# Two batches' bias additions on VectorE, the output norm one step later, two stack splits ahead of a sum

## The chip, the cores and the metric

The kernel runs on one core of a Trainium2 chip. The metric is the device time of one execution, in microseconds. Before the change it is 670.51 us, the median of three runs (668.83 to 671.59).

## What is computed

Eight sequences of 256 tokens, each a vector of 128, pass through one block: x + attention(norm(x)) + experts(norm(x)). The attention has 16 heads of 64 with a causal mask, and its attention matrix also serves as the adjacency of a two-layer graph network on the values. The experts are one shared network and eight routed ones, of which each token takes its two best.

```python
attn = softmax(where(causal_mask, mask_value, q @ k.T))
out = attn @ v
adj = clip(attn + eye(n), 0, 1)
deg = adj.sum(-1)
feats = v
for l in range(2):
    h = feats @ gnn_w[l] + gnn_b[l]
    h = (adj @ h) / deg
    feats = gelu(h + feats)
out = out + (feats @ lin_w + lin_b)
x + layer_norm(out @ Wo, gamma_out) + ffn
...
gates = sigmoid(xf @ Wg)
vals, idx = top_k(gates, 2)
out = (shared + routed) / 3
```

## The kernel before

Everything is in fp32; where TensorE takes rounded operands, a value is split in an upper and a lower half (the `_hi` and `_lo` tiles), the upper one copied by ScalarE and the lower one subtracted by VectorE. The eight sequences are eight passes, called batches: `first`, `second`, `third`, four times `mid`, `last`. In each, the 16 heads go in 8 pairs, one pair a step s of the loop `for s in range(PAIRS)`; the heads' work is then finished in two halves of 8 heads (`hf`), and a tail turns the summed values into stacks of two heads for the output product.

The order of the work is written out by hand for each engine. TensorE follows the list that `product_jobs` makes: each job takes the next of the 8 PSUM banks, and so waits until the job eight places ahead of it in the list has been read (`free_bank`, table `READ_BY`). The other engines have a function `batch(b)` each. All of them meet in semaphores: `need(engine, b, name, count)`.

The parts that matter here, with the lines of the kernel before:

- `set_diagonal` (L1019, VectorE, COPY_PREDICATED) sets the diagonal of a pair's matrix after its exponentials; TensorE then turns it (`turn`, L1459), ScalarE copies it into `et` (L770), and TensorE forms `layer1` (L1463 to L1465).
- `bias_v` (L676) and `bias_f1` (L684) add a bias row to 128x1024 values, once for each half of the heads, and `weigh_values` (L693, L695, L698) forms the attention output of a half in three instructions. All of them are GpSimd's. `scale_layer1` (L1040, L1042, VectorE) adds the biased values; ScalarE's `gelu1` (L813) follows. `scale_weigh2` (L1198) and `sum_layer2` (L1205) do the same for the second layer and `gelu2` (L827) follows. A `stack` job (L1502) needs `gelu2` and `values_out` (the end of `weigh_values`) of its half: stacks 0 to 3 the first half, 4 to 7 the second. `copy_stack` (L839) and `split_stack` (L1011) empty it, and `out` (L1389 to L1391) multiplies it.
- Output norm: the sum of a batch is copied by ScalarE (L907, `y_copied`), turned by TensorE as the job `out_turn` (L1521) in step 0 of the next batch, and normed by VectorE in `finish_stats` (L934 to L940) and `finish_norm` (L944). Between them GpSimd's `finish` takes a power (L621); after them it does two more instructions (L624, L627). `result_done` lets SyncE store the result (L421, `leave_result`).
- Expert blocks: 39 blocks of 128 rows, 7 in `third` and 8 in each `mid`: `bturn`, `bup`, `bdown` on TensorE, `block_hidden` (L1159, L1162) and `copy_by` (L1169) on VectorE. In `third` SyncE first stores a result (`leave_result`), then waits for the scatter, then loads the first four blocks (L430 to L433).
- Scatter and gather: GpSimd issues 32 indirect DMAs that put rows in expert order: 22 in `second` ahead of the value work, 6 at its end and 4 at the start of `third`. In `last` it issues 26 gathers ahead of the value work and 6 at its end; VectorE's `combine` (L1187) adds the gathered rows to the results, sequence by sequence: `combine(0)` in step 7, `combine(1)` after the first `sum_layer2`, the others in the tail.

## Time and profile before

| | |
|---|---|
| runs of the kernel before | 671.59, 668.83, 670.51 us |
| profiled execution, own time | 667.94 us |
| its span | 665.9 us |
| busy share PE, DVE, ACT, POOL | 83%, 72%, 65%, 45% |
| mean granted clock of TensorE | 0.955 |
| period of a mid batch | 74.7 us |

The profile is of one execution. PE is TensorE, PEld its weight loads, DVE VectorE, ACT ScalarE, POOL GpSimd, SPq SyncE's queue. A row of the timeline gives start and duration in us, engine, line, operation, output and inputs, and in brackets the idle time of the engine just ahead of it with what ended that. The period is the distance between two of GpSimd's powers (L621), 351.19, 425.89, 500.60 us.

### The profile page before, as it was taken

Reading aid. Unit: us, or ns where it says so; the run is one execution under the profiler, and the core shown is the slowest. Engines: PE = TensorE matmul, PEld = TensorE weight load, DVE = VectorE, ACT = ScalarE, POOL = GpSimd, SP = SyncE. Lnnn points to the kernel's source line nnn. Section 1 sums busy time; section 2 is a strip of 40 time slices with the busy share of each in tenths; the row PEclk is TensorE's granted clock in tenths of the full one; section 3 lists DMA queues with packets and bytes.
Section 4 is the critical chain, followed back from the end, with each engine's and each line's share of the span. In section 5 each row is a group of like instructions: output and inputs, shape, how many; then the busy total and the mean of one; then the engine's idle time right before and its main releaser. Section 6 shows DMA issues by size and latency. Waiting matters only on the chain.

```text
span 665.9 us, 13886 instructions
## 1 busy us (share of the span) xinstructions
PE 555.8 (83%) x4578; PEld 499.7 (75%) x4578; DVE 479.0 (72%) x1518; ACT 434.0 (65%) x1248; POOL 298.6 (45%) x205
## 2 busy tenths in 40 slices
PE   4789787982895989999899989999899989994662
PEld 3578676772785978898888978898888978884562
DVE  4799977754673678767777678768777678762995
ACT  3577655781574865687559865787559865795331
POOL 4624751479742355114521345114521345278781
PEclk9899888995997999999999999999999999999777
DMA  8300000110004122213040222213040220031011
GB/s 241 148 9 2 0 2 1 40 51 14 1 25 127 50 68 71 62 42 92 17 115 9 73 68 71 61 42 92 17 116 11 75 65 12 15 107 47 9 36 44
DMA packets 47541, 35.78 MB, mean 54 GB/s; under 512 B 5872, under 2 KB 45168, under 8 KB 47216
## 3 DMA queue, kind: packets, MB, share of 16 engines
q1 hardware_dynamic: 45136, 30.18, 15.5%
q0 software_dynamic: 2048, 4.20, 2.2%
q8 instruction: 38, 0.62, 0.4%
q10 hardware_dynamic: 288, 0.52, 0.2%
q14 instruction: 31, 0.25, 0.1%
HBM read 25.71 MB, written 9.18 MB: 52 GB/s over the span
## 4 chain that ended last, share of the span: by engine, by line
PE 47%; DVE 22%; issue 11%; POOL 9%; ACT 7%; DMA 1%; SPq 1%; POOLq 0%; DVEq 0%; ACTq 0%
PE psum L1389 5%; PE psum L1420 4%; PE psum L1487 4%; POOL rows L639 4%; POOL xs L632 4%; PE psum L1391 3%; PE psum L1390 3%; PE psum L1495 3%; PE psum L1459 3%; PE psum L1502 3%; ACT work L765 3%; PE psum L1463 3%; DVE h L1205 2%; PE psum L1426 2%; PE psum L1465 2%
## 5 line engine op out<-in xcount | busy, mean ns | idle before, releaser
L765 ACT ACTIVATE work<-work,negmax 128x128 f32<-128x128 f32 (+1 forms) x256 | 114.6, 455 | 28.1 <-DVE negmax L999 28.0
L1019 DVE COPY_PREDICATED work<-ident,D 128x512 f32<-128x512 uint32 x64 | 66.0, 1032 | 29.2 <-issue 29.0
L1459 PE MATMUL psum<-ident,work 128*128 128x128 f32 x384 | 54.3, 279 | 24.3 <-DVE work L1019 24.3
L676 POOL TENSOR_TENSOR h<-vh,b_row 128x1024 f32<-128x1024 f32 x16 | 37.4, 2342 | 79.6 <-ACT vh L775 79.5
L1459 PEld LDWEIGHTS psum<-ident,work 128*128 128x128 f32 x384 | 45.6, 145 | 26.2 <-issue 24.9
L1463 PE MATMUL psum<-vh,et 128*128 128x130 f32 x256 | 53.7, 292 | 12.2 <-ACT vh L775 10.0
L684 POOL TENSOR_TENSOR h<-f,b_row 128x1024 f32<-128x1024 f32 x16 | 40.0, 2501 | 51.2 <-ACT f L813 51.2
L770 ACT COPY et<-psum 128x384 f32<-128x384 f32 x128 | 56.2, 500 | 10.1 <-PE psum L1459 10.0
L693 POOL TENSOR_TENSOR vh<-vh,mx 128x1024 f32<-128x1024 f32 x16 | 39.6, 2474 | 50.9 <-DVE mx L1034 50.9
L1011 DVE TENSOR_TENSOR of_t_lo<-psum,of_t_hi 128x512 fp32r<-128x512 f32 x64 | 43.4, 688 | 23.7 <-ACT of_t_hi L839 23.1
L839 ACT CAST of_t_hi<-psum 128x512 fp32r<-128x512 f32 x64 | 36.7, 588 | 34.6 <-PE psum L1502 34.6
L1463 PEld LDWEIGHTS psum<-vh,et 128*128 128x128 f32 x256 | 40.6, 198 | 17.8 <-issue 14.9
L996 DVE CUSTOM_DVE_ANT_0 work<-psum,mask 128x256 f32<-128x256 f32 x128 | 53.7, 419 | 0.0
L1389 PE MATMUL psum<-of_t_hi,o_w_lo 128*128 128x256 f32 x128 | 41.9, 327 | 11.8 <-DVE of_t_lo L1011 11.8
L1464 PE MATMUL psum<-vh,et 128*128 128x130 f32 x256 | 51.4, 284 | 0.0
L1465 PE MATMUL psum<-vh,et 128*128 128x130 f32 x256 | 51.3, 283 | 0.0
L621 POOL TENSOR_TENSOR rstd<-var_eps,minus_half 128x2 f32<-128x2 f32 x8 | 5.7, 713 | 100.3 <-DVE var_eps L940 100.3
L765 ACT ACTIVATION_READ_ACCUMULATOR work<-work,negmax 128x1 f32 x256 | 50.6, 198 | 0.0
L775 ACT COPY vh<-psum 128x512 f32<-128x512 f32 x64 | 37.9, 593 | 18.3 <-PE psum L1391 18.3
L782 ACT COPY l<-psum 128x260 f32<-128x260 f32 x128 | 42.3, 379 | 9.0 <-PE psum L1465 9.0
L1006 DVE TENSOR_TENSOR qk_lo<-psum,qk_hi 128x384 fp32r<-128x384 f32 x64 | 35.3, 553 | 17.5 <-ACT qk_hi L757 16.9
L1487 PE MATMUL psum<-et,f 128*64 128x256 f32 x256 | 43.1, 399 | 4.5 <-ACT f L813 4.5
(230 smaller groups left out, 1851.2 us busy)
## 6 DMA issues: line engine op xcount, KB each, us to landing
blk<-in_L_ffn_We SPq DMA_DIRECT2D x117, 128.0 KB, 2.2
xb<-xs SPq DMA_DIRECT2D x39, 64.0 KB, 1.8
ys_rows<-yb SPq DMA_DIRECT2D x39, 64.0 KB, 1.6
xs<-f SPq DMA_DIRECT2D x2, 1024.0 KB, 7.0
x_in<-in_L_attn_x SPq DMA_DIRECT2D x8, 128.0 KB, 2.3
res<-yx SPq DMA_DIRECT2D x7, 128.0 KB
blk<-res SPq DMA_DIRECT2D x7, 128.0 KB
out<-blk SPq DMA_DIRECT2D x7, 128.0 KB, 1.8
```

Of the source, the lines that this page charges most:

```text
L765: nc.scalar.activation(e, e, ACT.Exp, bias=negmax[:, h, t:t + 1], scale=1.0, accum_out=D[:, h, t:t + 1]).then_inc(sem["exp_done"], 1)
L770: nc.scalar.copy(et[:, h, :], src[:, 0:3 * P]).then_inc(sem["et_copied"], 1)
L782: nc.scalar.copy(l1[:, h, :, :], src[:, 0:T * VHW].rearrange("p (t d) -> p t d", t=T)).then_inc(sem["layer1_copied"], 1)
L996: V.tensor_tensor_reduce(ex[:, h % 4, 1:3, :].rearrange("p k j -> p (k j)"), src[:, P:3 * P], mask1[:], 1.0, MASKED, ALU.add, ALU.max, mx[ ...
L1011: V.tensor_tensor(of_t[1][:, p % STACKS, :], bank("stack", p, b.kind), plain(of_t[0][:, p % STACKS, :]), ALU.subtract).then_inc(sem["stack ...
L1019: V.copy_predicated(ex[:, r:r + 2, 0:3:2, :], ident[:].bitcast(U32).unsqueeze(1).unsqueeze(1).to_broadcast([P, 2, 2, P]), bc(D[:, 2 * p:2 ...
L1389: pe.matmul(out, a_at(a[1]), b_at(b[0]), start=start, stop=False)
L1459: ins = pe.transpose(dst[:, k * P:(k + 1) * P], ex[:, i % 4, k, :], ident[:])
L1463: pe.matmul(dst[:, 0:VHW], et[:, i, 0:P], vh[:, 0, i, :], start=True, stop=True)
L1464: pe.matmul(dst[:, VHW:2 * VHW], et[:, i, P:2 * P], vh[:, 0, i, :], start=True, stop=False)
L1465: ins = pe.matmul(dst[:, VHW:2 * VHW], et[:, i, 2 * P:3 * P], vh[:, 1, i, :], start=False, stop=True)
L1487: pe.matmul(dst[rows, at:at + T * P], f1[:, 0, h, :], et[:, h, 0:2 * P], start=True, stop=False)
```

## The change

Four things are edited. In `second` and `last` the two `bias_v` and the two `bias_f1` are VectorE's, at step 4, after step 7's block work, after `norm_values` of half two, and ahead of `scale_weigh2` of half two; the 32 scatters all stand at the start of `second`, and in `last` the six late gathers stand between the two `weigh_values`. In the other batches GpSimd's second `bias_v` also waits for the last `diag_set`. The job `out_turn` and the two norm functions of VectorE move from step 0 to steps 1 (turn and statistics) and 2 (norm). In the tail `split_stack(1)` is ahead of `sum_layer2(1)`.

```diff
--- before.py
+++ after.py
@@ -78,8 +78,6 @@
             jobs += two("turn", s - 1)
         if s + 1 < PAIRS:
             jobs += two("scores", s + 1)
-        if s == 0 and not first:
-            jobs.append(("out_turn", 0))
         if s == 0 and second:
             jobs.append(("rrank", 0))
         if s != 1:
@@ -92,6 +90,8 @@
         jobs += bup(s)
         if s >= 1:
             jobs += two("layer1", s - 1)
+        if s == 1 and not first:
+            jobs.append(("out_turn", 0))
         if s == 2:
             jobs.append(("down", 0))
         jobs += bdown(s)
@@ -656,9 +656,7 @@
                 if b.kind == "second":
                     need(pool, b, "slots_set", 1)
                     pool.wait_ge(once["zeroed"], 16 * 3)
-                    scatter(range(11))
-                if b.kind == "third":
-                    scatter(range(14, TILES))
+                    scatter(range(TILES))
                 if b.kind == "last":
                     for u in range(BUFS):
                         pool.wait_ge(once[f"ys{u}"], 16 * (len(range(u, BLOCKS, BUFS)) + 1))
@@ -673,6 +671,8 @@
                     need(pool, b, "vh_copied", 4 * hf + 4)
                     if hf == 0:
                         need(pool, b, "gelu2_done", 0)
+                    else:
+                        need(pool, b, "diag_set", PAIRS)
                     pool.tensor_tensor(h1[:, :, hs, :], vh[:, :, hs, 0:DH],
                                        b1_row[:].unsqueeze(1).unsqueeze(1).to_broadcast([P, T, PAIRS, DH]),
                                        ALU.add).then_inc(sem["v_biased"], 1)
@@ -697,19 +697,17 @@
                     need(pool, b, "pool_chain", hf + 1 + chained)
                     pool.tensor_tensor(values, values, vo[:, :, hs], ALU.add).then_inc(sem["values_out"], 1)
 
-                bias_v(0)
-                if b.kind != "last":
-                    weigh_values(0)
-                bias_v(1)
-                bias_f1(0)
-                if b.kind == "last":
-                    weigh_values(0)
-                bias_f1(1)
-                weigh_values(1)
-                if b.kind == "second":
-                    scatter(range(11, 14))
+                transfers = b.kind in ("second", "last")
+                if not transfers:
+                    bias_v(0)
+                weigh_values(0)
                 if b.kind == "last":
                     gather(range(13, TILES), "gathered_b")
+                if not transfers:
+                    bias_v(1)
+                    bias_f1(0)
+                    bias_f1(1)
+                weigh_values(1)
 
             batch(It("first", None))
             batch(It("second", None))
@@ -1041,6 +1039,24 @@
                 need(dve, b, "v_biased", hf + 1)
                 V.tensor_tensor(h1[:, :, hs, :], weighed, h1[:, :, hs, :], ALU.add).then_inc(sem["layer1_sum"], 1)
 
+            def bias_v(b, hf):
+
+                hs = slice(hf * PAIRS, (hf + 1) * PAIRS)
+                need(dve, b, "vh_copied", 4 * hf + 4)
+                if hf == 0:
+                    need(dve, b, "gelu2_done", 0)
+                V.tensor_tensor(h1[:, :, hs, :], vh[:, :, hs, 0:DH],
+                                b1_row[:].unsqueeze(1).unsqueeze(1).to_broadcast([P, T, PAIRS, DH]),
+                                ALU.add).then_inc(sem["v_biased"], 1)
+
+            def bias_f1(b, hf):
+
+                hs = slice(hf * PAIRS, (hf + 1) * PAIRS)
+                need(dve, b, "gelu1_done", hf + 1)
+                V.tensor_tensor(h2[:, :, hs, :], f1[:, :, hs, :],
+                                b2_row[:].unsqueeze(1).unsqueeze(1).to_broadcast([P, T, PAIRS, DH]),
+                                ALU.add).then_inc(sem["f1_biased"], 1)
+
             def row_stats(b, g, link):
 
                 for n in range(4 * g, 4 * g + 4):
@@ -1218,22 +1234,23 @@
                     need(dve, b, "chain", count[0])
                 return link
 
-            y = bank("out_turn", 0)
-
             def finish_stats(b, link):
 
                 need(dve, b, "out_turn", 1)
+                y = bank("out_turn", 0, b.kind)
                 mean_var(2, lambda t: y[:, t * P:(t + 1) * P], link).then_inc(sem["y_var"], 1)
 
             def finish_norm(b):
 
                 need(dve, b, "y_rstd", 1)
+                y = bank("out_turn", 0, b.kind)
                 need(dve, b, "result_left", 0)
                 normed(lambda t: yn[:, t, :], lambda t: y[:, t * P:(t + 1) * P]).then_inc(sem["y_normed"], 1)
 
             def batch(b):
                 first, last, more = b.kind == "first", b.kind == "last", b.kind != "last"
                 second = b.kind == "second"
+                transfers = second or last
                 bhidden = lambda s: [block_hidden(b, n) for n in block_at(b.kind, 2, s)]
                 by = lambda s: [copy_by(b, n) for n in block_at(b.kind, 4, s)]
                 link = linker(b)
@@ -1241,22 +1258,20 @@
                 for s in range(PAIRS):
                     if s >= 1:
                         set_diagonal(b, s)
+                    if s == 2 and not first:
+                        finish_norm(b)
                     if s == 3:
                         add_down(b)
                     by(s)
                     if s + 1 < PAIRS:
                         mask_scores(b, s + 1)
                     if s == 0:
-                        if not first:
-                            finish_stats(b, link)
                         set_diagonal(b, s)
                     if s == 5:
                         norm_layers(b, 0, link)
                         norm_values(b, 0, link)
                     if s + 2 < PAIRS:
                         split_qk(b, s + 2)
-                    if s == 0 and not first:
-                        finish_norm(b)
                     if s == 0:
                         hidden(b)
                     bhidden(s)
@@ -1268,6 +1283,10 @@
                         row_norm(b, s - 1)
                     if first and 2 <= s <= 5:
                         attn_stats(b, s - 2, link)
+                    if transfers and s == 4:
+                        bias_v(b, 0)
+                    if s == 1 and not first:
+                        finish_stats(b, link)
                     if s == 6:
                         scale_layer1(b, 0, link)
                     if first and s == 6:
@@ -1285,9 +1304,13 @@
                         choose_best(b, link)
                 by(8)
                 bhidden(8)
+                if transfers:
+                    bias_v(b, 1)
                 norm_layers(b, 1, link)
                 scale_layer1(b, 1, link)
                 norm_values(b, 1, link)
+                if transfers:
+                    bias_f1(b, 0)
                 by(9)
                 bhidden(9)
                 scale_weigh2(b, 0)
@@ -1300,13 +1323,15 @@
                     need(dve, b, "xt_copied", 1)
                     turned_by_dve(bank("x_turn", 0, b.kind)).then_inc(sem["xt_split"], 1)
                 by(11)
+                if transfers:
+                    bias_f1(b, 1)
                 scale_weigh2(b, 2)
                 scale_weigh2(b, 3)
                 split_stack(b, 0)
-                sum_layer2(b, 1)
                 if more:
                     split_qk(b, PAIRS)
                 split_stack(b, 1)
+                sum_layer2(b, 1)
                 if more:
                     split_qk(b, PAIRS + 1)
                 for p in range(2, 8):
```

GpSimd's program in the batch `second` (rows of one engine in program order, with the semaphores that each waits for), before:

```order
L624 TENSOR_TENSOR yx<-yx,gamma_out_row 128x256 [waits y_normed,down_added]
L627 TENSOR_TENSOR yx<-yx,ffn 128x256 [waits pool_chain]
L632 DMA xs<-rows,slots 4992x128 [waits zeroed,slots_set]
L632 DMA xs<-rows,slots 4992x128 x21
L676 TENSOR_TENSOR h<-vh,b_row 128x2x512 [waits gelu2_done,vh_copied]
L693 TENSOR_TENSOR vh<-vh,mx 128x2x8x64 [waits norms_done]
L676 TENSOR_TENSOR h<-vh,b_row 128x2x512 [waits vh_copied]
L684 TENSOR_TENSOR h<-f,b_row 128x2x512 [waits gelu1_done] x2
L632 DMA xs<-rows,slots 4992x128 x6
```

and now:

```order
L624 TENSOR_TENSOR yx<-yx,gamma_out_row 128x256 [waits y_normed,down_added]
L627 TENSOR_TENSOR yx<-yx,ffn 128x256 [waits pool_chain]
L632 DMA xs<-rows,slots 4992x128 [waits zeroed,slots_set]
L632 DMA xs<-rows,slots 4992x128 x31
L693 TENSOR_TENSOR vh<-vh,mx 128x2x8x64 [waits norms_done]
L695 TENSOR_TENSOR l<-l,negmax 128x2x8x64
L698 TENSOR_TENSOR l<-l,vh 128x2x8x64 [waits pool_chain]
L693 TENSOR_TENSOR vh<-vh,mx 128x2x8x64 [waits norms_done]
L695 TENSOR_TENSOR l<-l,negmax 128x2x8x64
L698 TENSOR_TENSOR l<-l,vh 128x2x8x64 [waits pool_chain]
```

The four bias instructions are gone from it, and all 32 transfers are ahead of the six weighing instructions; the norm's two instructions are still ahead of the transfers.

TensorE in a `mid` batch, before: the end of the turns of step 1 and the next pair's scores (L1530), and the up product of the first expert block in step 2 (`xb_t,blk`):

```order
L1459 MATMUL psum<-ident,work 128x128 [waits diag_set,scores_masked]
L1459 MATMUL psum<-ident,work 128x128 x2
L1530 MATMUL psum<-work 128x128 [waits qk_split,vh_copied,y_normed]
...
L1390 MATMUL psum<-xa_t_lo,k_w_hi 128x256
L1391 MATMUL psum<-xa_t_hi,k_w_hi 128x256
L1415 MATMUL psum<-ident,xb 128x128 [waits blk0,layer1_copied]
```

and now, with the turn of the output (`ident,yx`) at the end of step 1:

```order
L1484 MATMUL psum<-ident,work 128x128 [waits diag_set,scores_masked]
L1484 MATMUL psum<-ident,work 128x128 x2
L1555 MATMUL psum<-work 128x128 [waits qk_split,vh_copied,scores_masked]
...
L1546 MATMUL psum<-ident,yx 128x128 [waits y_copied,et_copied]
L1546 MATMUL psum<-ident,yx 128x128
...
L1440 MATMUL psum<-ident,xb 128x128 [waits blk0,layer1_copied]
L1445 MATMUL psum<-xb_t,blk 128x128 [waits bx_copied,y_normed]
L1445 MATMUL psum<-xb_t,blk 128x128 x3
```

The wait for `y_normed` has moved from the scores of pair 2 to the up product of the block, since the bank of `out_turn` is another.

VectorE in the tail of a `mid` batch (`of_t_lo` is `split_stack`, `h<-h,f` is `sum_layer2`), before:

```order
L1198 TENSOR_TENSOR f<-psum,rG 128x512 [waits f1_biased,weigh2] x2
L1011 TENSOR_TENSOR of_t_lo<-psum,of_t_hi 128x512 [waits stack_copied]
L1205 TENSOR_TENSOR h<-h,f 128x2x512 [waits weigh2_scaled]
L1006 TENSOR_TENSOR qk_lo<-psum,qk_hi 128x384 [waits qk_copied]
L1011 TENSOR_TENSOR of_t_lo<-psum,of_t_hi 128x512 [waits stack_copied]
L1006 TENSOR_TENSOR qk_lo<-psum,qk_hi 128x384 [waits qk_copied]
```

and now:

```order
L1214 TENSOR_TENSOR f<-psum,rG 128x512 [waits f1_biased,weigh2] x2
L1009 TENSOR_TENSOR of_t_lo<-psum,of_t_hi 128x512 [waits stack_copied]
L1004 TENSOR_TENSOR qk_lo<-psum,qk_hi 128x384 [waits qk_copied]
L1009 TENSOR_TENSOR of_t_lo<-psum,of_t_hi 128x512 [waits stack_copied]
L1221 TENSOR_TENSOR h<-h,f 128x2x512 [waits weigh2_scaled]
L1004 TENSOR_TENSOR qk_lo<-psum,qk_hi 128x384 [waits qk_copied]
```

The sum stands behind the split of stack 1 and one `split_qk`.

## Rows read from the trace of the kernel before

**Rows 1.** The page's chain that ended last, by engine.

```profile
PE 47%; DVE 22%; issue 11%; POOL 9%; ACT 7%; DMA 1%; SPq 1%; POOLq 0%; DVEq 0%; ACTq 0%
```

**Rows 2.** Timeline of VectorE in a mid batch, step 7 and ahead.

```profile
359.51 0.74 DVE L1019 COPY_PREDICATED work<-ident,D 128x512 f32<-128x512 uint32 x1 [1.64 <-issue]
...
389.16 1.23 DVE L1042 TENSOR_TENSOR h<-l,h 128x1024 f32<-128x1024 f32 x1
390.31 2.70 DVE L1019 COPY_PREDICATED work<-ident,D 128x512 f32<-128x512 uint32 x1
```

**Rows 3.** Timeline of GpSimd in the same batch.

```profile
389.81 2.61 POOL L676 TENSOR_TENSOR h<-vh,b_row 128x1024 f32<-128x1024 f32 x1 [4.21 <-ACT vh L775]
...
409.89 2.22 POOL L698 TENSOR_TENSOR l<-l,vh 128x1024 f32<-128x1024 f32 x1
```

**Rows 4.** Timeline of TensorE in the same batch.

```profile
353.85 0.49 PE L1530 MATMUL psum<-work 64*128 64x128 f32 x4 [0.49 <-DVE yx L944]
...
360.42 1.06 PE L1420 MATMUL psum<-xb_t,blk 128*128 128x128 f32 x8
...
393.23 0.71 PE L1426 MATMUL psum<-blk,bhid 128*128 128x128 f32 x4 [1.78 <-DVE yb L1169]
...
414.31 0.38 PE L1389 MATMUL psum<-of_t_hi,o_w_lo 128*128 128x256 f32 x1 [1.29 <-DVE of_t_lo L1011]
```

**Rows 5.** The same batch's tail: VectorE's sum, ScalarE's gelu behind it.

```profile
410.84 2.35 DVE L1205 TENSOR_TENSOR h<-h,f 128x1024 f32<-128x1024 f32 x1
...
413.22 1.06 ACT L827 ACTIVATE l<-h 128x1024 f32<-128x1024 f32 x1 [1.00 <-DVE h L1205]
```

**Rows 6.** The same batch's head: statistics, norm, and ScalarE's copies of et.

```profile
350.13 0.49 DVE L934 BATCH_NORM_STATS2 stats<-psum 128x6 f32<-128x128 f32 x2
...
350.94 0.17 DVE L940 TENSOR_SCALAR var_eps<-mv 128x2 f32<-128x2 f32 x1
...
353.07 0.72 DVE L944 TENSOR_SCALAR yx<-psum,mv,rstd 128x128 f32<-128x128 f32 x2
...
355.17 0.86 ACT L770 COPY et<-psum 128x384 f32<-128x384 f32 x2
```

**Rows 7.** The batch third: what TensorE waited for, and SyncE's queue.

```profile
PE psum L1415 <- DMA blk<-in_L_ffn_We: 6.7, 1, 6.7
...
198.94 0.36 SPq L421 DMA_DIRECT2D res<-yx  x1
206.42 0.34 SPq L430 DMA_DIRECT2D xb<-xs  x1
```

**Rows 8.** The batch second: GpSimd's timeline, and TensorE's stack 4.

```profile
124.34 1.41 POOL L632 DMA_INDIRECT xs<-rows,slots  x1 [8.33 <-DVE block_e L1143]
...
143.89 1.51 POOL L632 DMA_INDIRECT xs<-rows,slots  x1 [0.31 <-issue]
...
153.00 2.19 POOL L676 TENSOR_TENSOR h<-vh,b_row 128x1024 f32<-128x1024 f32 x1
...
156.99 1.92 POOL L695 TENSOR_TENSOR l<-l,negmax 128x1024 f32<-128x1024 f32 x1
...
184.70 0.66 PE L1502 MATMUL psum<-ident,l 128*128 128x128 f32 x4
```

**Rows 9.** The batch last: timelines of GpSimd, VectorE and ScalarE.

```profile
603.37 0.94 POOL L639 DMA_INDIRECT rows<-ys_rows,slots  x1 [0.31 <-issue]
...
612.12 0.94 POOL L639 DMA_INDIRECT rows<-ys_rows,slots  x1 [0.30 <-issue]
...
619.03 5.04 DVE L1187 SCALAR_TENSOR_TENSOR blk<-rows,weight,blk 128x128 f32<-128x128 f32 x4
...
634.59 6.50 DVE L1187 SCALAR_TENSOR_TENSOR blk<-rows,weight,blk 128x128 f32<-128x128 f32 x4
...
644.05 1.06 ACT L827 ACTIVATE l<-h 128x1024 f32<-128x1024 f32 x1 [5.58 <-DVE h L1205]
```

**Rows 10.** The list of DMA issues: count, us to landing.

```profile
rows<-ys_rows,slots POOLq DMA_INDIRECT x32, 2.7
```

## The prediction

> **What bounds the kernel now.** I read the chain of waits first: TensorE carries 47% of it, VectorE 22%, GpSimd 9%, ScalarE 7%, and 11% is issue [rows 1]. So there is no single bound, and each kind of batch has to be read by itself in the timelines. The four `mid` batches are alike to some 0.1 us, 74.7 us each; TensorE runs there without a gap from step 1 to step 6, and stands three times: 1.78 us in step 7, 1.29 us in the tail, 0.49 us in step 1 [rows 4]. `second` and `last` are bound by GpSimd's transfers, `third` waits 6.7 us for its first expert block [rows 7].
>
> What the reader is to see in step 7: the COPY_PREDICATED that sets a diagonal takes 0.74 us when alone and 2.70 us at 390.31, where GpSimd's L676 (389.81 for 2.61 us) is under way [rows 2, 3]. It ends 0.6 us after that one. So the two engines took turns: the diagonal waited for GpSimd, and behind it a VectorE copy that frees a bank, and behind this TensorE. The same in the tail: `sum_layer2` took 2.35 us at 410.84 while L698 ran until 412.11 [rows 3, 5]; a 128x1024 addition alone takes 1.23 us [rows 2]. The Trainium skill, SBUF — State Buffer, section SBUF: two separate sides, calls this pair of ports an exclusive lock that one instruction holds to its end.
>
> **The sum, part by part.** It is made against the profiled execution's own 667.94 us, which lies 2.57 us under the median of 670.51; I carry the difference over to the median.
>
> *GpSimd's second `bias_v` waits for the last diagonal (third and mid).* The diagonal ends at 390.31 + 0.74 = 391.05 instead of 393.01: 1.96 us earlier. TensorE's idle 1.78 us ahead of 393.23 [rows 4] goes, and the turns, the last layer1 and the gelu behind them follow. Queued behind the new wait on GpSimd are this bias, the bias of f1 and the weighing of half two. The two biases now run from 391.1 to about 395.7 (2.19 us, the length when alone [rows 8], and some 2.4 for the other); the next VectorE instruction with two SBUF inputs comes then at about 395.7, so I let it go free. Bounds: 0 (the wait only moves to that instruction) and 2.0. Taken 1.95, since what waits is read directly: 5 x 1.95 = 9.75 us saved.
>
> *`split_stack(1)` ahead of `sum_layer2(1)`.* Where L698 holds the sum until 412.1, the split of stack 1 (0.7 us) fits ahead at no cost: it ends at 412.3, not 414.25. TensorE's 1.29 us at 414.31 [rows 4] go, but the gelu of half two (413.22 [rows 5]) becomes 0.3 us later, and stack copies 2 and 3 are behind it on ScalarE. The output product of stack 2 then starts at about 415.8 for 416.4: 0.6 us saved, five times, 3.0 us. Bounds 0 and 1.29. In `first` no GpSimd instruction is in the way, so the sum and the gelu are simply later: 0.4 us lost.
>
> *The norm one step later, in mid.* The head up to the first layer1 hangs on ScalarE's copies of et at 355.17 [rows 6], so the 0.49 us that TensorE waits for `y_normed` at 353.85 [rows 4] buy nothing. The statistics (350.13 to 351.11, 0.98 us [rows 6]) go in the 1.64 us in which VectorE is idle ahead of the diagonal at 359.51 [rows 2]. The norm (0.72 us) comes behind this diagonal, at 360.15 to 360.87. The up product of the first block, at 360.42 [rows 4], now needs the bank that the norm frees: it starts at about 360.95. TensorE has no slack after that, so 0.53 us are lost; its own 0.22 us of turning is inside these. VectorE's next masks are as much later, and ScalarE has more slack than that before its next copy. 4 x 0.53 = 2.1 us lost. Bounds: 0.2 and 1.2 (the whole norm and more on the path).
>
> *The same in third.* The norm's end moves from 353.79 to 360.87 in mid's times, 7.1 us. GpSimd's two instructions and the store follow it, the store's issue from 198.94 [rows 7] to 206.0 in third's times. Then SyncE waits for the landing (1.5 us) and only then loads the blocks. The scatter, which it waited for until 205.6, is long done, yet the first load goes from 206.42 to about 208.7: 2.3 us lost where TensorE already waits. Bounds 1.5 and 4.
>
> *second.* The scatter began at 124.34 and 22 transfers lasted to 153.00 [rows 8], 1.264 us apart but for a few. Now the statistics are ahead of the slots (0.98), then a diagonal (0.65 of its 0.74 ahead of what follows), the norm (0.72) and GpSimd's two instructions with their hops (1.5): the start is at 128.15. 32 transfers end at 128.15 + 28.66 + 10 x 1.264 = 169.45. Three weighing instructions of 1.92 or a little more [rows 8] give the first half at 175.5, three more the second at 181.6. The 9 us of biases are gone from GpSimd, but ten transfers of 12.6 us came ahead. Stack 0 is at 175.6; `sum_layer2(1)` now waits in VectorE's order for stack 1, meets the last weighing instruction, runs until 182.8, and its gelu ends at 183.9. Stack 4 was at 184.70 [rows 8]. The copies of two stacks are behind that gelu. I take no gain, and 0.5 us of loss for one held-up transfer (below): +0.5. Bounds -1.7 (VectorE gets the port first) and +3.8 (the whole delay of the start).
>
> *last.* The gathers start behind the norm's end and GpSimd's two instructions, so all 26 go 6.9 us later than before, the last from 612.12 to 619.0 [rows 9]. Landing takes 2.7 us [rows 10]; so `combine(0)`, which waits for it and began at 619.03 behind the held biases, now begins at about 621.3. It has the three weighing instructions beside it as it had three of GpSimd's before, when its four instructions took 5.04 us [rows 9]: done at 626.6. Then VectorE, with GpSimd back at transfers, does bias, scaling and sum of half two (4.0), the norms (0.6), a bias (1.2), two scalings (1.3) and the sum (1.2): 634.9. `combine(1)` meets the second weighing, and was 6.50 us then [rows 9]: 641.5. A bias (1.2), two scalings (1.3), two splits (1.3) and the sum (1.1) bring the gelu of half two to 646.4, for 644.05 [rows 9]. TensorE, though, starts its output products behind the first split already, which ends at 644.65 where it ended at 642.89, and its stacks and products then take longer than the rest: 1.8 us later, and +2.0 with a transfer held up. Bounds -3.3 (`combine(1)` free, 1.2 us instead of 6.5) and +6.9 (the whole shift of the gather).
>
> *The four biases on VectorE* are 4 x 1.23 = 4.9 us of its time in each of two batches. In `second` they lie in its idle gaps or ahead of a wait for GpSimd, and cost nothing by themselves; with GpSimd's part of the path gone they would cost up to these 4.9 us. In `last` three of them are in the sequence above.
>
> Sum: -9.75 - 3.0 + 0.4 + 2.1 + 2.3 + 0.5 + 2.0 = -5.45 us. 667.94 - 5.45 = 662.5, and from the median **665.1 us**.
>
> One transfer of 22 took 1.51 us, at 143.89 [rows 8], while VectorE's L1040 of 1.22 us was under way; beside the L1040 of `last` a gather took its 0.94 us, at 603.37 [rows 9]. So 0.55 us for one in two. [...]
>
> **The rivals.** (1) *The late norm decides the transfer batches: slower.* If every us of the later start reaches the end, because the weighing and not VectorE's sequence ends last there, `second` costs 3.8 and `last` 6.9 us: -9.75 - 3.0 + 0.4 + 2.1 + 2.3 + 3.8 + 6.9 = +2.75, 673.3 us. It decides from the point where both together lose more than 8 us. For it: the transfers are issued without a gap worth the name, and the weighing stands right behind them. Against: 9 us of biases leave this engine in each batch.
> (2) *The lock's wait only moves.* GpSimd's two biases, one right behind the other, hold the scaling L1040 or the sum. Then half of the 9.75 us is left: -0.6 us, 669.9. For it: the biases end and L1040 begins at the same 395.7 by my count, with nothing to spare. Against: up to that point VectorE reads PSUM in each instruction, and those ran at their usual length beside GpSimd.
> (3) *The transfer batches win.* VectorE gets the port first, `combine(1)` takes 1.2 us, and `second` gains 1.2: -5.45 - 5.3 - 1.7 = -12.4 us, 658.1. For it: who comes first may turn on 0.1 us. Against: both times that a combine met weighing it took 5 us or more.
> (4) *Each bias holds up a transfer:* 4 x 0.55 in `second` for the 0.5 taken, +1.7 us, 666.8 us. For and against: one of two.
>
> **How the numbers follow.** The forecast has 0.50, rival 1 0.10, rival 2 0.19, rival 3 0.16, rival 4 0.05. No change is within 0.5% of 670.51, 667.2 to 673.9, about what a measurement of this kernel can tell. Faster than 667.2: 0.45 of the forecast's 0.50 (a third batch and a combine both at their upper bounds put the rest inside), 0.16 of rival 3, 0.04 of rival 4: 0.65. Slower than 673.9: 0.04 of rival 1 and 0.04 in which the head loses its upper bound too: 0.08. The rest, 0.27, is same. The range is from rival 3, 658, over the forecast's own 662 to 668, to 671.5, which leaves out most of rival 1.
>
> **What would show it.** Right: each last COPY_PREDICATED of third and mid at 0.74 us, the mid period at 72.7 us, TensorE's idle 0.5 us for the norm in step 2, the first gather 6.9 us later in its batch, the first block load of third 2.3 us later. Wrong: L1040 or L1042 of half two at over 2 us in mid (rival 2); GpSimd's last weighing in `last` ahead of TensorE's stack 4 without a gap (rival 1); a combine of four instructions at 1.2 us (rival 3); scatters of 1.5 us in a row (rival 4). A mid period above 74 us would make the prediction wrong as a whole.

## The result and the profile after

| | before | after |
|---|---|---|
| median of 20 runs each, us | 670.18 | 668.03 |
| lowest and highest, us | 667.7, 673.01 | 666.0, 670.89 |
| profiled execution, us | 667.94 | 669.55 |
| its span, granted clock | 665.9, 0.955 | 667.8, 0.944 |

The ratio is 0.9965, 95% interval [0.9952, 0.9978]: 1.5 to 3.2 us faster; the medians differ by 2.15 us. The forecast was 5.45 us faster, so the sign is right and the size is less than half. The profiled execution of after lies 1.5 us above its median and that of before 2.2 us below its own, so the two spans must not be subtracted; batches can be compared, one by one.

A batch is measured here from one of ScalarE's copies of y_t (L907 before, L905 after) to the next, in us:

| batch | before | after | difference | forecast |
|---|---|---|---|---|
| first | 104.10 | 106.95 | +2.85 | +0.4 |
| second | 87.12 | 88.38 | +1.26 | +0.5 |
| third | 81.88 | 82.28 | +0.40 | -0.25 |
| mid, each of four | 74.70 | 73.33 | -1.37 | -2.02 |
| last | 81.83 | 84.75 | +2.92 | +2.0 |
| after the last copy | 12.16 | 12.11 | -0.05 | 0 |

The batch first can't be read so: over all profiles of this study it takes 103.2 to 108.0 us, with a granted clock between 0.90 and 0.98, whatever the code. All other batches miss the forecast on the same side, by 0.65 to 0.9 us each. second and third vary too, by about 1 us between profiles of the same code: where third's own code is that of the change, it took 81.55 to 82.53 us.

The chain that ended last in the page of after, by engine, and its row of the diagonal:

```profile
PE 37%; DVE 25%; issue 13%; POOL 11%; ACT 11%; DMA 1%; POOLq 0%; SPq 0%; DVEq 0%; ACTq 0%
```

```profile
L1017 DVE COPY_PREDICATED work<-ident,D 128x512 f32<-128x512 uint32 x64 | 54.3, 848 | 28.6 <-issue 28.4
```

TensorE has 37% of the chain for 47% [rows 1], GpSimd 11% for 9% and ScalarE 11% for 7%: more of the end is set by waits for other engines than before. The COPY_PREDICATED takes 848 ns in the mean, though 0.74 us when alone. What is left over is mostly one of 2.16 us in each mid batch (385.61 below), in step 6 beside GpSimd's weighing, which was there before as well.

**A mid batch.** Timelines of VectorE, GpSimd, ScalarE and TensorE (two places) in the second of the four mid batches, which begins at 350.95:

```profile
363.28 0.72 DVE L942 TENSOR_SCALAR yx<-psum,mv,rstd 128x128 f32<-128x128 f32 x2
...
365.16 0.54 DVE L997 TENSOR_SCALAR negmax<-mx 128x4 f32<-128x4 f32 x1
...
385.61 2.16 DVE L1017 COPY_PREDICATED work<-ident,D 128x512 f32<-128x512 uint32 x1
...
394.50 0.73 DVE L1017 COPY_PREDICATED work<-ident,D 128x512 f32<-128x512 uint32 x1
...
400.07 1.23 DVE L1038 TENSOR_TENSOR l<-l,rG 128x1024 f32<-128x1024 f32 x1
...
414.59 1.22 DVE L1221 TENSOR_TENSOR h<-h,f 128x1024 f32<-128x1024 f32 x1
```

```profile
364.95 0.73 POOL L627 TENSOR_TENSOR yx<-yx,ffn 128x256 f32<-128x256 f32 x1
...
395.38 2.20 POOL L676 TENSOR_TENSOR h<-vh,b_row 128x1024 f32<-128x1024 f32 x1 [5.59 <-DVE work L1017]
397.52 2.37 POOL L684 TENSOR_TENSOR h<-f,b_row 128x1024 f32<-128x1024 f32 x1
```

```profile
350.95 0.47 ACT L905 ACTIVATE yx<-psum,out_bias 128x256 f32<-128x256 f32 x1 [1.79 <-PE psum L1416]
...
365.74 0.40 ACT L763 ACTIVATE work<-work,negmax 128x128 f32<-128x128 f32 x1 [0.70 <-DVE negmax L997]
...
415.84 1.06 ACT L825 ACTIVATE l<-h 128x1024 f32<-128x1024 f32 x1 [1.23 <-DVE h L1221]
```

```profile
364.05 1.16 PE L1445 MATMUL psum<-xb_t,blk 128*128 128x128 f32 x8
```

```profile
418.15 0.39 PE L1414 MATMUL psum<-of_t_hi,o_w_lo 128*128 128x256 f32 x1 [0.52 <-DVE of_t_lo L1009]
```

The last diagonal (394.50) takes 0.73 us, where it took 2.70 [rows 2], and GpSimd's two biases run behind it alone (2.20 and 2.37 us), as forecast. The scaling that comes next on VectorE is free as well (1.23 us at 400.07), so the wait did not move there. But in the batch's own time it begins at 394.50 - 350.95 = 43.55, for 390.31 - 347.80 = 42.51 before: 1.04 us later. This is the price of the late norm, as the run with the early norm shows further down, and I had put it at 0.53. The first half of it is as forecast: the norm ends at 364.00, and TensorE's up product (364.05) starts at 13.10 of the batch where it started at 12.62 [rows 4]. The second half is a row that I did not look for. VectorE's `negmax` at 365.16, four numbers a lane, takes 0.54 us instead of 0.17. GpSimd's L627, the last instruction behind the norm, runs from 364.95 to 365.68, and negmax ends at 365.70. ScalarE's exponents wait for it (0.70 us at 365.74). The Trainium skill (SBUF — State Buffer, section SBUF: two separate sides) counts a VectorE operation in a two-port mode among those that need the shared pair of ports; by that rule an instruction of this kind waits however small it is, and the trace agrees.

In the tail the split of stack 1 does come first, and the sum (414.59) is down from 2.35 us to 1.22. TensorE still waits 0.52 us at 418.15, since ScalarE's copies of the next stacks are behind the later gelu (415.84).

**second.** Timelines of GpSimd, VectorE, ScalarE and TensorE:

```profile
131.44 1.23 POOL L632 DMA_INDIRECT xs<-rows,slots  x1 [0.19 <-issue]
...
161.69 1.41 POOL L632 DMA_INDIRECT xs<-rows,slots  x1 [0.30 <-issue]
...
168.58 1.31 POOL L632 DMA_INDIRECT xs<-rows,slots  x1 [0.31 <-issue]
...
172.72 0.96 POOL L632 DMA_INDIRECT xs<-rows,slots  x1 [0.30 <-issue]
...
177.56 2.17 POOL L698 TENSOR_TENSOR l<-l,vh 128x1024 f32<-128x1024 f32 x1
...
183.57 2.21 POOL L698 TENSOR_TENSOR l<-l,vh 128x1024 f32<-128x1024 f32 x1
```

```profile
161.05 1.22 DVE L1056 TENSOR_TENSOR h<-f,b_row 128x1024 f32<-128x1024 f32 x1
...
167.85 1.21 DVE L1056 TENSOR_TENSOR h<-f,b_row 128x1024 f32<-128x1024 f32 x1
...
184.37 2.50 DVE L1221 TENSOR_TENSOR h<-h,f 128x1024 f32<-128x1024 f32 x1
```

```profile
186.90 1.06 ACT L825 ACTIVATE l<-h 128x1024 f32<-128x1024 f32 x1 [1.83 <-DVE h L1221]
187.86 1.54 ACT L837 CAST of_t_hi<-psum 128x512 fp32r<-128x512 f32 x3
```

```profile
179.88 1.09 PE L1527 MATMUL psum<-ident,l 128*128 128x128 f32 x4 [11.37 <-POOL l L698]
...
188.06 0.63 PE L1527 MATMUL psum<-ident,l 128*128 128x128 f32 x4 [0.72 <-DVE qk_lo L1004]
...
190.03 0.60 PE L1527 MATMUL psum<-ident,l 128*128 128x128 f32 x4
```

The batch begins at 106.95. The scatter starts at 24.5 of it (forecast 24.05), and 32 transfers take 42.2 us for the 41.3 of the forecast: five take over 1.2 us, where most take 0.96. Of the four biases on VectorE two hold up a transfer (the 1.41 us at 161.69 and the 1.31 us at 168.58), two don't. Which, is a matter of timing: the two held transfers began 0.64 and 0.73 us after their bias did, and both ended 0.83 us after its end; beside the other two biases (at 141.01 and 152.40) the transfers began 0.13 us ahead of the bias or over 1.1 us after its start, and took their 0.96 us. The two cases from which I had made "one in two" lie the same way: 143.89 is 0.54 us behind the start of its L1040, and 603.37 is 0.12 us ahead of its own.

TensorE now waits 11.37 us for the weighing of the first half (179.88), where before it did not wait for GpSimd in this tail at all, and its first stack product takes 1.09 us for 0.66. The sum runs from 184.37 to 186.87, held by L698. Stack 4 starts at 81.1 of the batch, for 80.6 before [rows 8]: the +0.5 that I had. But stack 5 follows it after 1.97 us, where it took 1.21 before: behind the gelu (186.90) ScalarE has three stack copies in a row.

**third.** TensorE's wait, SyncE's queue, and windows (stretch, length, TensorE's busy time, granted clock, DMA share, GB/s); the last two windows are of the kernel before:

```profile
PE psum L1440 <- DMA blk<-in_L_ffn_We: 8.7, 1, 8.7
```

```profile
209.92 0.36 SPq L421 DMA_DIRECT2D res<-yx  x1
212.71 0.34 SPq L430 DMA_DIRECT2D xb<-xs  x1
```

```profile
203.00:208.00 5.00, 4.72 (x39) 1.00 0.02 5
208.00:213.00 5.00, 0.11 (x1) 0.83 0.09 26
213.00:218.00 5.00, 1.15 (x6) 0.50 0.53 158
218.00:223.00 5.00, 5.00 (x33) 0.64 0.71 195
```

```profile
206.00:211.00 5.00, 0.45 (x2) 0.62 0.49 124
211.00:216.00 5.00, 5.00 (x36) 0.70 0.64 192
```

The store is issued at 209.92, which is 14.59 of the batch (forecast 14.8), and the first load at 17.38 (forecast 17.5); TensorE waits 8.7 us for 6.7 [rows 7]. The windows show one thing more: TensorE was busy at 1.00 before the wait, and at its end and behind it the granted clock is 0.50 and 0.64, the lower of its two levels for most of 10 us. The wait of 6.7 us before the change had the same behind it (0.62 and 0.70).

**last.** VectorE's timeline, and TensorE's wait:

```profile
620.33 5.18 DVE L1203 SCALAR_TENSOR_TENSOR blk<-rows,weight,blk 128x128 f32<-128x128 f32 x4 [14.34 <-DMA rows<-ys_rows,slots]
...
632.47 5.54 DVE L1221 TENSOR_TENSOR h<-h,f 128x1024 f32<-128x1024 f32 x1
637.92 3.19 DVE L1203 SCALAR_TENSOR_TENSOR blk<-rows,weight,blk 128x128 f32<-128x128 f32 x4
```

```profile
PE psum L1512 <- ACT f L811: 13.4, 1, 13.4
```

`combine(0)` begins at 620.33, 49.4 of the batch, to 0.1 us where the forecast had it. It stands behind 14.34 us of idle VectorE, and TensorE waits 13.4 us for f. The next sum was forecast at 1.2 us and takes 5.54, the next combine at 6.5 and takes 3.19: the waits for GpSimd's weighing changed places.

### The profile page after: what moved, and what is told of

It is laid out like the page before. It is cut to its first block, busy times and chain, and to the rows that moved or that the text cites. A ratio compares the mean times of both kernels' runs of the same rounds, so it can differ in the third digit from the quotient of the medians.

```text
span 667.8 us, 13892 instructions
## 1 busy us (share of the span) xinstructions
PE 561.1 (84%) x4578; PEld 501.7 (75%) x4578; DVE 470.8 (70%) x1526; ACT 432.9 (65%) x1248; POOL 272.3 (41%) x197
## 4 chain that ended last, share of the span: by engine, by line
PE 37%; DVE 25%; issue 13%; POOL 11%; ACT 11%; DMA 1%; POOLq 0%; SPq 0%; DVEq 0%; ACTq 0%
POOL xs L632 5%; PE psum L1414 5%; ACT work L763 4%; POOL rows L639 4%; PE psum L1416 4%; PE psum L1415 3%; PE psum L1512 3%; PE psum L1527 3%; PE psum L1520 3%; PE psum L1445 3%; DVE work L994 3%; DVE negmax L997 3%; DVE blk L1203 2%; PE psum L1451 2%; PE psum L1488 2%
## 5 line engine op out<-in xcount | busy, mean ns | idle before, releaser
L1017 DVE COPY_PREDICATED work<-ident,D 128x512 f32<-128x512 uint32 x64 | 54.3, 848 | 28.6 <-issue 28.4
L1488 PE MATMUL psum<-vh,et 128*128 128x130 f32 x256 | 52.4, 286 | 19.6 <-ACT vh L773 10.3
L693 POOL TENSOR_TENSOR vh<-vh,mx 128x1024 f32<-128x1024 f32 x16 | 37.6, 2350 | 52.8 <-DVE mx L1032 52.7
L1512 PE MATMUL psum<-et,f 128*64 128x256 f32 x256 | 45.1, 416 | 16.3 <-ACT f L811 16.3
L1484 PE MATMUL psum<-ident,work 128*128 128x128 f32 x384 | 52.7, 274 | 1.1 <-DVE work L1017 1.1
L1527 PE MATMUL psum<-ident,l 128*128 128x128 f32 x256 | 40.0, 282 | 13.9 <-POOL l L698 11.4
L676 POOL TENSOR_TENSOR h<-vh,b_row 128x1024 f32<-128x1024 f32 x12 | 26.2, 2187 | 61.9 <-ACT vh L773 34.0
L1490 PE MATMUL psum<-vh,et 128*128 128x130 f32 x256 | 50.0, 278 | 0.0
L1489 PE MATMUL psum<-vh,et 128*128 128x130 f32 x256 | 50.0, 278 | 0.0
L763 ACT ACTIVATION_READ_ACCUMULATOR work<-work,negmax 128x1 f32 x256 | 49.2, 192 | 0.0
L1484 PEld LDWEIGHTS psum<-ident,work 128*128 128x128 f32 x384 | 44.0, 142 | 3.2 <-issue 1.6
```

The source lines that it names most:

```text
L763: nc.scalar.activation(e, e, ACT.Exp, bias=negmax[:, h, t:t + 1], scale=1.0, accum_out=D[:, h, t:t + 1]).then_inc(sem["exp_done"], 1)
L1017: V.copy_predicated(ex[:, r:r + 2, 0:3:2, :], ident[:].bitcast(U32).unsqueeze(1).unsqueeze(1).to_broadcast([P, 2, 2, P]), bc(D[:, 2 * p:2 ...
L1484: ins = pe.transpose(dst[:, k * P:(k + 1) * P], ex[:, i % 4, k, :], ident[:])
L1488: pe.matmul(dst[:, 0:VHW], et[:, i, 0:P], vh[:, 0, i, :], start=True, stop=True)
L1489: pe.matmul(dst[:, VHW:2 * VHW], et[:, i, P:2 * P], vh[:, 0, i, :], start=True, stop=False)
L1490: ins = pe.matmul(dst[:, VHW:2 * VHW], et[:, i, 2 * P:3 * P], vh[:, 1, i, :], start=False, stop=True)
```

## The experiments

All ratios are to the kernel before, run on the same chip as the version. The exchange, here and below, is the part of the change in which, in second and last, the four biases go to VectorE and the transfers come together on GpSimd. My theory after reading the trace was that the parts add up batch by batch, with the late norm as the dear one; the rival was that the exchange loses by itself.

**One part alone: the diagonal's wait.**

```diff
                     if hf == 0:
                         need(pool, b, "gelu2_done", 0)
+                    elif b.kind not in ("second", "last"):
+                        need(pool, b, "diag_set", PAIRS)
```

> Of the change this has only GpSimd's wait for the last diagonal ahead of its second bias_v, in first, third and mid. Theory (the parts add up, each as the two traces show it batch by batch): the diagonal keeps 0.74 us instead of 2.70, five times 1.97 us, so -9.8 us, ratio 0.985, mid period 72.7 us. Rival (the wait of the lock moves to the next VectorE instruction with two SBUF inputs when the norm is early): half of it, mid period 73.7, ratio 0.993, and L1040 or the second sum longer than before.

Measured: 661.42 us, ratio 0.9863 [0.9846, 0.9879]; mid 72.90 us, third 80.17; second (87.35) and last (81.86) as before. VectorE's timeline in a mid batch:

```profile
379.61 2.16 DVE L1021 COPY_PREDICATED work<-ident,D 128x512 f32<-128x512 uint32 x1
...
388.51 0.73 DVE L1021 COPY_PREDICATED work<-ident,D 128x512 f32<-128x512 uint32 x1
```

The diagonal of step 6 (379.61) is held beside the weighing as before, the last one, at 388.51, is free and 1.97 us shorter. The batch gains 1.80 us: what TensorE had waited, 1.78 [rows 4], and not what VectorE got back. The theory holds but for this 0.17 us; the rival falls.

**One part alone: the split ahead of the sum.**

```diff
                 split_stack(b, 0)
-                sum_layer2(b, 1)
                 if more:
                     split_qk(b, PAIRS)
                 split_stack(b, 1)
+                sum_layer2(b, 1)
```

> Of the change this has only the split of stack 1 ahead of the sum of half two, in every batch. Theory: third and mid gain what the aligned traces show between the last diagonal and the batch's end, 0.44 us each, so a mid period of 74.3 us; first loses the 1.35 us by which its tail grew; in all -0.9 us, ratio 0.999. Rival (my forecast's sizes): 0.6 us five times and 0.4 lost in first, -2.6 us, ratio 0.996, mid period 74.1. Rival 2 (the gelu of half two is the path): no gain in mid at all, 74.7, and the ratio above 1.001.

Measured: 667.77 us, ratio 0.9951 [0.9933, 0.9969]; mid 74.10 us. So a mid batch gains 0.60 us, my forecast's size and not the 0.44 of the theory. third gained 0.24; second (89.04 for 87.12) and last (82.42 for 81.83) lost. Over these seven batches that is 0.1 us gained, and the ratio says 3.3: what the swap is worth as a whole the two measures leave open.

**The norm put back in step 0,** all else as changed.

```diff
+        if s == 0 and not first:
+            jobs.append(("out_turn", 0))
...
-        if s == 1 and not first:
-            jobs.append(("out_turn", 0))
...
+                        if not first:
+                            finish_stats(b, link)
...
+                    if s == 0 and not first:
+                        finish_norm(b)
...
-                    if s == 1 and not first:
-                        finish_stats(b, link)
```

(`finish_norm` at s == 2 goes as well.)

> The changed kernel with the out_turn product, the statistics and the norm back in step 0; all else as changed. Theory (the late norm costs 1.04 us in each mid, of which 0.4 us is negmax held by GpSimd's L627, and its later start of scatter and gather is what second and last lost): mid period 72.3 us, 4.2 us; third 2.3 us; second 1.3 and last 2.9 at least: 10.7 us less than the changed kernel, 657.3 us, ratio 0.981. Rival (second and last lose by the exchange of transfers and biases itself, not by the norm): 6.5 us less, 661.5 us, ratio 0.987, and second and last as long as with the change, 88.4 and 84.8 us.

Measured: **646.22 us, ratio 0.9629** [0.9606, 0.9653]. second 84.57, third 74.29, mid 72.29, last 78.18. The late norm costs 22 us, twice what even the theory said: 1.04 in each mid batch, 3.8 in second, 8.0 in third and 6.6 in last. The theory had taken as its cost in these three only what they were longer than before; the exchange's own gain was hidden under it. TensorE's wait in third, SyncE's queue there, and the first combine of last:

```profile
PE psum L1440 <- DMA blk<-in_L_ffn_We: 3.1, 1, 3.1
```

```profile
197.94 0.36 SPq L421 DMA_DIRECT2D res<-yx  x1
201.81 0.34 SPq L430 DMA_DIRECT2D xb<-xs  x1
```

```profile
596.52 4.51 DVE L1203 SCALAR_TENSOR_TENSOR blk<-rows,weight,blk 128x128 f32<-128x128 f32 x2 [8.13 <-DMA rows<-ys_rows,slots]
```

third begins at 190.22, so the store goes at 7.7 of the batch and the first load at 11.6 (15.2 before, 17.4 with the change). The wait is 3.1 us and the clock of the batch 1.00. In last VectorE is idle 8.13 us ahead of the combine, for 14.34. The 3.8 us of second are nearly the whole delay of the transfers' start (24.5 us of the batch for 20.1), as rival 1 had it.

**second and last as before** in what GpSimd does, the rest as changed: the scatter in its two old pieces, the biases on GpSimd, the later gathers last.

```diff
-                    scatter(range(TILES))
+                    scatter(range(11))
+                if b.kind == "third":
+                    scatter(range(14, TILES))
...
-                transfers = b.kind in ("second", "last")
...
-                transfers = second or last
+                transfers = False
```

> The changed kernel with second and last as before in what GpSimd does (biases on GpSimd, 22 scatters in second and 36 in third, order of gathers); the norm stays late, the diagonal's wait holds for first, third and mid, the split comes first. Theory (the late norm costs, the exchange gains by itself): second and last are longer still than with the change, by up to the 3.8 and 6.9 us of the later start less what the 9 us of biases hide: 668 to 676 us, ratio 0.997 to 1.01, mid unchanged at 73.3. Rival (the exchange loses by itself): both are shorter than with the change, by 1.3 and 2.9 us, 663.8 us, ratio 0.990.

(The counts in that text are wrong: 16 tiles are 32 transfers, 22 and 6 of them in second and 4 in third.)

Measured: 677.79 us, ratio 1.0111 [1.0089, 1.0134]; second 90.42, third 85.84, last 88.97, mid 73.3. The exchange gains 2.0, 3.6 and 4.2 us even beside the late norm. The rival falls. Rival 1 had priced the late norm at 3.8 us in second and 6.9 in last; without the exchange, but with the swap's part in them, they lose 3.3 and 7.1 to the kernel before.

**Third's block loads ahead of the store.**

```diff
-                leave_result(b, place_of(b) - 1, place_of(b) * 16)
                 if first_loads:
                     sp.wait_ge(once["scattered"], 16 * 2 * TILES)
                     for n in range(BUFS):
                         load_block(b, n)
+                leave_result(b, place_of(b) - 1, place_of(b) * 16)
```

> The changed kernel, with the loads of third's first four expert blocks ahead of the result's store in SyncE's order. Theory (the late norm costs third 7 to 8 us because SyncE's store, at 14.59 us of the batch, stands ahead of the first block load, at 17.38, and TensorE waits 8.7 us for that block): the loads go during second, the wait of 8.7 us goes, third 73.6 us for 82.3, and the whole 8.7 us less, 659.3 us, ratio 0.984. Rival (third's loss is TensorE's and VectorE's own order, as in mid, and the scatter): third stays above 80 us, ratio above 0.995.

Measured: 657.1 us, ratio 0.9818 [0.9793, 0.9843]; third 71.79 us, mid and last as with the change, second 89.27. SyncE's queue:

```profile
171.39 0.34 SPq L430 DMA_DIRECT2D xb<-xs  x1
...
207.13 0.38 SPq L421 DMA_DIRECT2D res<-yx  x1
```

The loads go at 171 us, 21 us before third begins, and nothing there waits for a block. The gain is 10.5 us, not 8.7: TensorE's busy time in third is 68.99 us for 70.96, its granted clock 1.00 for 0.94. So the wait costs its 8.7 us and 2.0 us of work at the lower clock behind it.

**A small addition behind the norm.** GpSimd's L627 adds one column of each row and leaves out the other 127.

```diff
-                pool.tensor_tensor(yn, yn, ffn[:], ALU.add)
+                pool.tensor_tensor(yn[:, :, 0:1], yn[:, :, 0:1], ffn[:, :, 0:1], ALU.add)
```

> The changed kernel, in which GpSimd adds the result of the down product to one column of the output in place of 128 (the output lacks the rest of that addition); this makes its second instruction behind the norm short. Theory (of the 1.04 us that the late norm costs a mid batch, half is TensorE's wait for the norm's bank, and half that VectorE's negmax in step 2 takes 0.54 us for 0.17, held until this addition ends, and ScalarE's exponents wait for it): negmax 0.17 us again, mid 72.8 us for 73.33, ratio to before 0.994. Rival (the bank alone decides, ScalarE makes the rest good): mid 73.2 or more.

Measured: 663.16 us, ratio 0.9904 [0.9875, 0.9933]; mid 72.88 us. VectorE and GpSimd in a mid batch:

```profile
362.42 0.17 DVE L997 TENSOR_SCALAR negmax<-mx 128x4 f32<-128x4 f32 x1
```

```profile
362.20 0.20 POOL L627 TENSOR_TENSOR yx<-yx,ffn 128x2 f32<-128x2 f32 x1
```

negmax is at 0.17 us again and the batch 0.45 us shorter; what is left of the late norm is 72.88 - 72.29 = 0.59 us, of which the bank that TensorE waits for is 0.48. Theory held, rival fell. third and last are 1.2 and 1.3 us shorter as well, which the theory had not said.

**The exchange alone,** on the kernel before: the same lines as in the diff of the change for second and last, nothing else.

> The kernel before with only the exchange in second and last: all scatters together in second, four biases on VectorE, the later gathers ahead of the weighing of half two. Theory (parts add up: the run with the early norm less the diagonal's wait and the split): second 84.6, third 76.7, last 78.8 for 87.1, 81.9 and 81.8, mid 74.70: 10.9 us less than before, 660.4 us, ratio 0.984. Rival (the exchange gains only together with the diagonal's wait, as third's GpSimd work is shorter then): below 6 us.

Measured: 657.08 us, ratio 0.98 [0.9772, 0.9828]; second 83.93, third 78.29, mid 74.70, last 76.57. It gains 13 us by itself by the ratio, 11.7 by these batches (the rival said below 6). By batch the theory missed: third was to be 76.7, last 78.8. In third TensorE waits 3.0 us for its block, as with the early norm, yet its busy time is 70.36 us for 68.75 there: this time the lower clock did follow. A window of it, and VectorE in last:

```profile
206.00:211.00 5.00, 4.22 (x24) 0.68 0.63 187
```

```profile
623.51 1.23 DVE L1219 TENSOR_TENSOR h<-h,f 128x1024 f32<-128x1024 f32 x1
624.65 6.46 DVE L1201 SCALAR_TENSOR_TENSOR blk<-rows,weight,blk 128x128 f32<-128x128 f32 x4
```

Here the sum is free (1.23 us) and the combine behind it held (6.46); with the change it is the other way round. last is 1.6 us shorter than with the early norm and the split first. Some 0.6 us of that is the split; which instruction meets the weighing may be the rest, and was not tried by itself.

**combine(0) behind the sum.**

```diff
                     if last and s == 7:
                         dve.wait_ge(once["res_loaded"], 16 * (B - 1))
-                        dve.wait_ge(once["gathered_a"], 16 * 2 * 13)
-                        combine(b, 0, link)
...
                 sum_layer2(b, 0)
                 if last:
+                    dve.wait_ge(once["gathered_a"], 16 * 2 * 13)
+                    combine(b, 0, link)
                     combine(b, 1, link)
```

> The changed kernel with combine(0) of last moved behind sum_layer2(0), right ahead of combine(1). Theory (last pays for the late gather because VectorE stands 14.3 us at combine(0) for the landing, and the norms, scalings and sums are queued behind it, where TensorE waits 13.4 us for f): VectorE's sequence runs ahead of the gathers, GpSimd's second weighing (end at 69.1 us of the batch) becomes the bound, last about 78.5 us for 84.75, ratio to before 0.987. Rival (GpSimd's transfers and weighing bound last already): last within 1.5 us of 84.75.

Measured: 661.5 us, ratio 0.9871 [0.9843, 0.9898]; last 77.96 us, 6.8 less, the theory's size. VectorE's timeline there:

```profile
616.57 1.23 DVE L1221 TENSOR_TENSOR h<-h,f 128x1024 f32<-128x1024 f32 x1
```

The sum of half one is done at 617.8, 48.2 of the batch, where with the change it ended at 67.1.

**The swap in third and mid alone.**

```diff
+                ahead = b.kind in ("third", "mid")
+                if not ahead:
+                    sum_layer2(b, 1)
                 if more:
                     split_qk(b, PAIRS)
                 split_stack(b, 1)
-                sum_layer2(b, 1)
+                if ahead:
+                    sum_layer2(b, 1)
```

> The changed kernel with the split of stack 1 ahead of the sum in third and mid alone; in first, second and last the sum is first again. Theory (where GpSimd does not hold the sum, the swap only makes the last gelu and stacks 2 and 3 later): second 0.6 to 1.9 us and last 0.6 to 1.6 us shorter than with the change (88.4 and 84.75), first within its spread of 103 to 107 us, ratio to before 0.994. Rival (the swap costs nothing there): second and last unchanged, ratio 0.9965.

Measured: 665.09 us, ratio 0.992 [0.9896, 0.9944]; second 86.06 us for 88.38 (and 89.27 and 89.22 in the two other profiles with the same second), last 84.17 for 84.75. TensorE in second:

```profile
185.26 0.66 PE L1531 MATMUL psum<-ident,l 128*128 128x128 f32 x4
...
186.47 0.60 PE L1531 MATMUL psum<-ident,l 128*128 128x128 f32 x4
```

With the sum first, stack 4 is at 79.55 of the batch, for 81.1, and stack 5 follows in 1.21 us. So in the changed kernel the swap costs 2.3 us in second (3.2 by the other two) and 0.6 in last; the theory holds.

**Three versions together.** The early norm with both moves above; then the swap in third and mid alone as well; then last's later gathers behind the weighing of half two.

> The changed kernel with the norm back in step 0, third's block loads ahead of the store, and combine(0) behind sum_layer2(0). Theory (third still waits 3.1 us for its block and last 8.1 us at combine(0) when the norm is early): third 71.2 us for 74.3, last 72.5 us for 78.2 since GpSimd's last weighing then comes 6.9 us earlier than in the run with the late norm, mid 72.3: 637.5 us, ratio 0.952. Rival (last is bound by GpSimd's transfers with either norm): last 76 us or more, ratio 0.957.

Measured: 638.73 us, ratio 0.9536 [0.9511, 0.9561]; third 71.35, last 74.00 (72.5 expected by the theory, 76 or more by the rival), mid 72.30.

> As the run before it, with the split ahead of the sum in third and mid alone. Theory: 1 to 2.5 us less than that, ratio 0.950. Rival: no difference between the two.

Measured: **636.52 us, ratio 0.9502** [0.947, 0.9534]; second 83.25, last 72.54. This is the fastest kernel of the study, 5% under the kernels before and after.

```diff
                 if not transfers:
                     bias_v(1)
                     bias_f1(0)
                     bias_f1(1)
                 weigh_values(1)
+                if b.kind == "last":
+                    gather(range(13, TILES), "gathered_b")
```

> As the run before it, with last's remaining gathers behind the weighing of half two on GpSimd. Theory (these gathers, some 8 us, stand ahead of the weighing on which stack 4 waits): last 3 us shorter or more, ratio 0.945. Rival (VectorE's combines against the weighing's lock decide): last as before it.

Measured: 637.24 us, ratio 0.9503 [0.9475, 0.953]; last 74.40. GpSimd's last weighing ended 7 us earlier in the batch (57.9 for 64.9), and the batch became 1.9 us longer: the theory fell. VectorE shows what the rival had named:

```profile
605.57 6.15 DVE L1203 SCALAR_TENSOR_TENSOR blk<-rows,weight,blk 128x128 f32<-128x128 f32 x8
```

Beside the earlier weighing (601.75 to 609.69) the eight combine instructions take 6.15 us, for 2.44 in the run before it, and the scaling of half two behind them starts 3.3 us later in the batch (61.1 for 57.8).

## Why the prediction missed

**Its mechanisms, one by one.** The lock on the last diagonal: forecast 9.75 us, alone 9.2 us (0.0137 of 670), right; the 1.95 us for each should have been TensorE's idle 1.78, and it was 1.80 in mid and 1.71 in third. The swap: 0.6 us in each mid batch, right; 0.24 in third. The times of the late starts (scatter, store, first load, combine(0)) were right within 0.5 us. The rivals of a moved lock (2), of winning transfer batches (3) and of four held transfers (4) did not happen; two of four biases held one.

**The late norm in mid** is the first step that failed, a term that was mis-sized: 1.04 us for 0.53, 2.0 us over four batches. The failed words are "ScalarE has more slack than that before its next copy". I followed the norm's own 0.72 us through VectorE's order, but not the GpSimd instructions that it moves along, though I named this same lock two paragraphs earlier. Its bounds of 0.2 and 1.2 did hold the value.

**The swap in second and last** is the second: it had no cost in the sum. I saw that the gelu of half two ends at about the time of stack 4 and that "the copies of two stacks are behind that gelu", and took nothing for it. It costs 2.3 and 0.6 us. That second still missed by no more than 0.8 us is luck: without the swap it takes 86.06 us, 1.1 less than before, where the forecast's other terms said 0.5 more. Two errors of opposite sign partly cancelled.

**third's longer wait** was timed right (2.2 us later, forecast 2.3; the wait itself grew by 2.0). TensorE's busy time behind it is 70.96 us for 70.33, but another profile of the same code took 81.55 us for third, 0.33 less than before and what the forecast said. So whether third missed at all stays open.

**last** missed by 0.9 us: 0.6 is the swap. Without it last takes 84.17 us, 2.3 more than before for the 2.0 of the forecast. The held sum and the combine behind it take 8.7 us together, for the 7.7 of the forecast.

Batch by batch the misses are 2.6 us in the four mid batches (2.0 the norm, 0.6 the diagonal's size), 0.8 in second, 0.65 in third and 0.9 in last: 4.9 us, more than the 3.3 between 5.45 and 2.15. The ratio's interval is about 1 us to each side, and first, which varies by 5 us, is in every median; the rest of the gap is not explained.

**The sum hid what mattered.** Priced by parts, the runs give: diagonal -9.2, swap -3.3, exchange -13.4 (from ratio 0.98), late norm +22.5 (ratio 0.9965 less 0.9629): -3.4 for a measured -2.3. The intervals of the parts come to some 3 us to each side together, and the same sum over the seven batches of the profiles gives +2.0 for a measured -0.9, so the parts are known to about 3 us and not better; the sizes of the exchange and of the late norm are far above that. The forecast set the exchange against the norm's delay inside second and last, and came to +0.5 and +2.0. That net was nearly right. But third's wait, which the exchange alone shortens from 6.7 us to 3.0 by clearing the four transfers of the scatter, which ran until 204.3, out of third, was passed over with the words that the scatter "is long done", without asking what third would be with the scatter gone and the store where it was. So the text never said that one edit threw away what three others brought. Rival 1 had the right suspect at a price of 8.2 us more; it was given 0.10. Its mechanism, that the weighing ends last, holds in second, where TensorE waits 11.37 us for it; in last TensorE waits 13.4 us for f, which stands behind combine(0) on VectorE, as the forecast had it.

## What to carry to other kernels

When a change mixes edits, price each against the kernel without it, in both settings, and don't net two large terms of one batch: a small net can be a large gain undone by a move that nobody needs. When an instruction is moved, follow what the other engines do behind it and what small operations of the shared ports these then meet. A step that ends in a DMA queue (a store, a first transfer) is late for all that is queued behind it; moving loads ahead of it can be worth more than any shortening.

## What the hardware showed

A lock holds small instructions too: 128x4 took 0.54 us for 0.17 beside a GpSimd addition of 0.73. A wait of 8.7 us cost 10.5, since TensorE was granted 0.50 and 0.64 of its clock in two stretches of 5 us at its end and behind it. A wait of 3.0 to 3.1 us in the same place went either way: with the early norm the batch's clock stayed 1.00, with the exchange alone a stretch of 5 us behind it was granted 0.68. What decided between them these runs don't show. A transfer that GpSimd issues was held by a VectorE addition of 1.22 us when it began 0.5 to 0.7 us into the addition, and then ended 0.83 us behind it; one that began 0.13 us ahead took its usual 0.96 us. Which of two VectorE instructions pays for GpSimd's weighing (the sum 5.5 and the combine 3.2 us, or 1.2 and 6.5) changed between kernels, with sums of 8.7 and 7.7 us.
